# Graph attention on 8192 nodes: the weight products of the first block on GpSimd instead of VectorE

### What does this kernel compute?

```python
# x: (8192, 128), adj: (8192, 8192) of 0 and 1, W: (128, 128), a: (64, 1)
h = jnp.maximum(_layernorm(x), 0.0)
h = (h @ W).reshape(n, 4, 32)
src = jnp.einsum('nhd,d->nh', h, a[:32, 0])
dst = jnp.einsum('nhd,d->nh', h, a[32:, 0])
e = src[:, :, None] + dst.T[None, :, :]
e = jnp.where(e > 0, e, 0.2 * e)
e = jnp.where(adj[:, None, :] > 0, e, -9e15)
attn = softmax(e, axis=-1)
out = jnp.einsum('nhm,mhd->nhd', attn, h).reshape(n, 128)
x = x + _layernorm(out) * gamma + beta
```

### Which lines change?

In the first block the 28 products of `h` with the exponentials (14 groups of two, 128 x 528 fp32 elements each) are issued on GpSimd, in one loop after it has made the mean term, and no longer on VectorE; each pair still waits for the low parts of the group before. VectorE also makes the comparison of head 1 in steps 5, 21, 37 and 53, which ScalarE made before.

```diff
         def dve_signs(t):
 
-            return [0] if t % 2 == 0 or t % 8 == 7 or t < NT and t % 16 == 5 else [0, 1]
+            return [0] if t % 2 == 0 or t % 8 == 7 else [0, 1]
@@ GpSimd
                 nc.gpsimd.tensor_copy(mean_rows[64:96].rearrange("p h c -> p (h c)"), split[64:96, 1]).then_inc(mean_made, 1)
                 pool.sem_clear(pool_step)
+                pool.wait_ge(mean_made, 1)
+                pool.wait_ge(expU_negated, 2)
+                pool.wait_ge(h_copied, PSTEPS)
+                for g in range(FIRST_G, WSTEPS):
+                    pool.wait_ge(lo_made, 2 * g)
+                    for k, ex in enumerate((expU, expV)):
+                        nc.gpsimd.tensor_tensor(xl[k], haug[:, g * WG:(g + 1) * WG],
+                                                over(ex[:, g * WG:(g + 1) * WG, :], HA), ALU.mult).then_inc(scaled, 1)
@@ VectorE
                     if t == 0:
                         dve.wait_ge(hsum_made, 1)
-                    if g < WSTEPS and t % WG == 0:
-                        dve.wait_ge(lo_made, 2 * g)
-                        scale(g, xl)
                     if t + 1 < STEPS:
                         signs(t + 1)
```

### Where does the old version spend its time?

One profiled execution on the slowest core, in us unless ns is written; L12 is line 12 of the kernel. 1 busy time (PEld: TensorE's weight loads), 2 busy tenths in 40 slices (PEclk: granted clock), 3 DMA queues, 4 the chain that ended last, 5 costly groups with the idle time before them and its releaser, 6 DMA issues.

```text
span 1580.8 us, 55709 instructions
## 1 busy us (share of the span) xinstructions
PE 1527.6 (97%) x25067; PEld 1457.3 (92%) x25067; DVE 1532.2 (97%) x2049; ACT 1502.5 (95%) x1556; POOL 107.1 (7%) x94
## 2 busy tenths in 40 slices
PE   7788889999999999999999999999999999999996
PEld 7688888999999999999999999999999999999996
DVE  6799999999999999999999999999999999999997
ACT  5799999999999999999999999999999999999994
POOL 5310000010100101000000101001010101001010
PEclk7989999999999999999999999999999999999998
DMA  6578899999899999999998899899999989998861
GB/s 192 150 183 236 188 254 220 235 262 246 242 243 271 229 262 243 240 240 259 265 250 244 240 253 243 251 255 250 245 243 266 252 228 256 260 232 229 240 153 36
DMA packets 374705, 366.92 MB, mean 232 GB/s; under 512 B 276288, under 2 KB 301760, under 8 KB 374464
## 3 DMA queue, kind: packets, MB, share of 16 engines
q1 hardware_dynamic: 373424, 362.80, 87.1%
q10 hardware_dynamic: 1040, 0.52, 0.1%
HBM read 291.70 MB, written 4.46 MB: 187 GB/s over the span
## 4 chain that ended last, share of the span: by engine, by line
PE 83%; DVE 1%; ACT 0%; issue 0%; DVEq 0%; ACTq 0%
PE psum L1109 42%; PE psum L1106 26%; PE psum L1114 7%; PE psum L1112 7%; PE psum L1103 0%; DVE hbig L827 0%; ACT hbig L971 0%; DVE x_res L851 0%; DVE hbig L832 0%; DVE hbig L830 0%; DVE below L846 0%; DVE feat L846 0%; DVE hbig L840 0%; DVE below L840 0%; DVE feat L837 0%
## 5 line engine op out<-in xcount | busy, mean ns | idle before, releaser
L1109 PE MATMUL psum<-weights,maskB 128*128 128x132 f16 x12288 | 1404.1, 223 | 0.0
L1106 PE MATMUL psum<-weights,edge_cols 128*128 128x264 f16 x4096 | 1139.0, 278 | 28.1 <-DVE maskB L802 28.1
L1109 PEld LDWEIGHTS psum<-weights,maskB 128*128 128x128 fp8e4 x12288 | 1052.6, 98 | 66.5
L1114 PE MATMUL psum<-weights,maskB 128*128 128x66 f16 x4096 | 802.4, 196 | 0.0
L1112 PE MATMUL psum<-weights,maskB 128*128 128x66 f16 x4096 | 794.3, 194 | 0.0
L958 ACT ACTIVATE below<-s_first,steep 128x1024 fp8e4<-128x1024 f32 x676 | 708.8, 1143 | 12.9 <-DVE maskB L802 11.6
L958 ACT ACTIVATE below<-hbig,steep 128x1024 fp8e4<-128x1024 f32 x672 | 703.5, 1147 | 12.6 <-DVE maskB L802 11.4
L802 DVE TENSOR_TENSOR maskB<-below,edge_cols 128x2048 uint16<-128x2048 uint16 x512 | 627.5, 1226 | 16.1 <-PE psum L1114 10.8
L1106 PEld LDWEIGHTS psum<-weights,edge_cols 128*128 128x128 fp8e4 x4096 | 401.7, 98 | 29.7 <-issue 29.3
L1114 PEld LDWEIGHTS psum<-weights,maskB 128*128 128x128 fp8e4 x4096 | 400.3, 98 | 0.2 <-issue 0.2
L1112 PEld LDWEIGHTS psum<-weights,maskB 128*128 128x128 fp8e4 x4096 | 395.3, 97 | 0.0
(11 more groups left out here) (105 smaller groups left out, 380.6 us busy)
## 6 DMA issues: line engine op xcount, KB each, us to landing
region<-in_adj_dram SPq DMA_DIRECT2D x256, 1024.0 KB, 8.7
hbig<-sd_scratch SPq DMA_DIRECT2D x32, 256.0 KB, 7.1
s_first<-sd_scratch SPq DMA_DIRECT2D x24, 256.0 KB, 7.8
edge_cols<-region SPq DMA_TRANSPOSE x256, 5.0
x_res<-in_x_dram SPq DMA_DIRECT2D x8, 512.0 KB, 10.5
out_dram<-x_res SPq DMA_DIRECT2D x16, 256.0 KB, 7.9
weights<-in_x_dram SPq DMA_DIRECT2D x7, 512.0 KB, 7.1
weights<-in_x_dram ACTq DMA_DIRECT2D x1, 512.0 KB, 4.2
```

What stands on the lines that cost most here:

```text
L1106: nc.tensor.matmul(acc_u[it][:, ::2], edge_cols[:, group % 2, j, cols], weights_all[:, k, ::2], start=k == 0, stop=False, skip_group_check ...
L1109: nc.tensor.matmul(acc[it][:, h::H], maskB[:, t % NMASK, h, cols], w[:, h::H], start=False, stop=False, skip_group_check=True)
L1114: last = nc.tensor.matmul(acc[it][:, H - 1:2 * H:H], mB, w[:, H - 1::3 * H], start=False, stop=False, skip_group_check=True)
```

### How long did it take before?

| | |
|---|---|
| median of 3 runs | 1581.45 us (1579.29 to 1581.86) |
| the profiled execution | 1582.56 us, span 1580.8 us |
| busy in the span: TensorE / VectorE / ScalarE / GpSimd | 97% / 97% / 95% / 7% |
| 100 to 120 us: PE / DVE / ACT / POOL busy | 19.98 / 19.93 / 20.00 / 0.00 us |
| 160 to 200 us: PE / DVE / ACT / POOL busy | 34.94 / 39.90 / 38.76 / 0.00 us |
| 300 to 360 us: PE / DVE / ACT / POOL busy | 60.00 / 58.66 / 60.00 / 4.33 us |
| chain of waits that ended last | PE 83%, DVE 1% of the span |

### What did the forecast say?

The prediction took VectorE to bound the first steps: 34 us of standstills plus 3 for comparisons, less 19 for removed multiplications, some 18 us slower, and perhaps 3 more at the start. It expected 1601 us, range 1586 to 1615.

### Did it help?

Change in run time: +0.89%.

The changed kernel takes 1594.79 us (1591.64 to 1597.43), beside 1580.47 us before: the ratio is 1.0089, with a 95% interval from 1.0072 to 1.0106, that is 11 to 17 us slower. The profiled execution took 1592.43 us, with a span of 1590.8 us, 10.0 us more than before.

What follows compares the result with a forecast made beforehand.

Steps and rivals of the forecast that it cites:

- VectorE bounds the first steps, and what is lost there stays to the end: First steps: VectorE busy 39.90 of 40 us from 160 to 200 us; TensorE full only from 300 us.
- VectorE stands still while GpSimd works on SBUF: First block: each of GpSimd's 28 multiplications stops VectorE for 1.2 us, half of an addition's 2.43; 34 us in all.
- ScalarE does not bound here, and without the standstills 16 us would be gained: First steps: ScalarE loses four comparisons without bounding; if GpSimd's multiplications fit beside VectorE's work, 16 us gained, 1565 us.
- The four comparisons cost 3 us: First block: VectorE takes over four comparisons of 0.75 us each, adding 3 us.
- GpSimd's late start costs perhaps 3 us: Start: ScalarE's first product conversion waits until about 90 us, not 84.0, holding back its next comparisons; perhaps 3 us more.
- The sum: VectorE's account in the first block: 34 + 3 - 19, some 18 us slower, before the loss at the start.
- less 19: First block: 28 multiplications of 0.70 us taken from VectorE, about 19 us saved.

### Why the kernel became slower, and what the prediction had wrong

The main cause: VectorE stands still while GpSimd works on its products. Each of the 28 products on GpSimd makes VectorE stand still for 0.85 us, read from a pair of comparisons that takes 2.23 us in place of 1.41 and an edge conversion that takes 2.10 in place of 1.22, while VectorE itself had made a product in 0.67. VectorE sets the pace in the first block, so 0.85 put in place of 0.67 is a loss, although VectorE has fewer instructions. With GpSimd computing the same products into a spare buffer that nobody reads, beside VectorE's own, the kernel took 1609.56 us, 1.0132 to 1.0192 times the time before, and 16 steps took 6.8 us longer: 8 products of 0.85 us. With GpSimd's products cut to four elements, the waits left in place, it took 1577.75 us, 17 us less than the changed kernel.

The Trainium skill states such a rule in "SBUF — State Buffer", section "Who interferes with whom": GpSimd's SBUF port pair is VectorE's second one, and a VectorE instruction in a two-port mode, or one with two SBUF inputs beside a GpSimd instruction that reads SBUF, and the GpSimd instruction exclude each other for a whole instruction. The traces agree for the kinds with two inputs, mask (2.09 for 1.21 us) and product (a pair 2.21 for 1.33). Comparison (1.56 for 0.74) and edge conversion (2.10 for 1.22) stand still as well; in which mode they ran, the traces do not show.

The traces, cut at VectorE's own instructions, show where each kernel wins or loses (us; "steps begin" is VectorE's first comparison; the first group runs from there to the first pair of subtractions, the 13 groups from that pair to the last, the rest to the end of the span):

| what runs | steps begin | first group | 13 groups | rest |
|---|---|---|---|---|
| the kernel before | 77.5 | 13.3 | 166.7 | 1323.3 |
| the changed kernel | 76.7 | 16.2 | 173.8 | 1324.1 |
| both engines make the products | 80.0 | 15.0 | 188.8 | 1324.2 |
| GpSimd's products cut to four elements | 73.9 | 15.6 | 156.3 | 1327.7 |
| the four comparisons moved alone | 77.2 | 13.3 | 169.4 | 1323.1 |
| the products moved alone | 80.1 | 16.2 | 172.3 | 1327.3 |
| the first group back on VectorE | 73.9 | 13.3 | 173.8 | 1323.3 |

When the steps begin depends on work ahead of anything that the change or an experiment touches; the traces differ there by up to 6 us, and it is left out of the comparison. With both engines at the products the 13 groups take 22.1 us more than before, which is 26 products of 0.85 us.

Point by point:

- VectorE bounds the first steps, and what is lost there stays to the end: right. From the first comparison on, the profiled execution of the changed kernel takes 10.8 us more than that before: 2.9 us in the first group, 7.1 in the 13 groups after it, and 0.8 in all the rest.
- VectorE stands still while GpSimd works on SBUF: right in the mechanism, off in the size. The prediction took half of an addition of 1056 elements (2.43 us), 1.2 us, for a product of 528, 34 us for 28; the standstill measured 0.85, so 24 us. Scaling one instruction's time to another of a different form was the faulty step. With both operands read in full, in place of one repeated, the kernel took 1594.68 us, as the changed kernel, and the standstill was the same, so the repeated operand is not the reason; what is stays open.
- ScalarE does not bound here, and without the standstills 16 us would be gained: wrong. With the products cut to four elements the kernel was only 4 us faster than before. ScalarE was then busy for all of 160 us (100 to 260 us) and VectorE waited for it; at the change of blocks TensorE waited 3.6 us for ScalarE's copies. Before, ScalarE was busy for 156.9 of these 160 us, which left it little room. Of the some 12 us that were missing, some 8 are ScalarE's by an estimate: some 4 in the 13 groups (48.1 us for 16 steps in place of the 47 that VectorE's own account allows) and 4.4 in the rest. The others lie in the first group, where GpSimd's products still came late. This step did not enter the sum, which went by VectorE alone, but it sets what any relief of VectorE can bring here.
- The four comparisons cost 3 us: right. Moved alone they made the kernel 1.0021 times as long (1.0006 to 1.0036), about 3 us, and the 13 groups 2.7 us longer. With GpSimd's products in place, they cost nothing that could be measured: without them the kernel took 1594.40 us, beside 1594.79. In that profiled execution the 13 groups were 1.5 us shorter, but TensorE waited 2.9 us at the change of blocks for ScalarE's copies. ScalarE has the four comparisons to make there, which would explain the wait; it is not shown that they cause it.
- GpSimd's late start costs perhaps 3 us: right in kind, and not above what was measured. ScalarE waited 3.55 and 1.37 us for the first two products and VectorE 2.34 us for ScalarE. With the first group given back to VectorE the kernel took 1587.70 us, 1.0056 times the time before in place of 1.0089: some 5 us less, from 1 to 9. In the traces it is 3.7 us from the first comparison on: 2.9 in the first group, 0.8 in the rest.

The sum came out at 18 us plus 3 for the start; 1601 us was forecast, some 20 us above the time before, and 14 were measured. With the measured sizes the sum is 24 (not 34) plus 3, less 19, plus the 2.3 us of waiting at the start: 10 us, and the profiled executions differ by 10.8 from the first comparison on. So the one term that was mis-sized was 10 us too high, and the forecast was off by only 6: the 4 us that the medians have over the sum stand in none of its terms, and that they made up part of the error is luck.

Where these 4 us come from is not settled. The interval begins at 11 us. The two shorter executions of the changed kernel (1591.64 and 1592.43 us) had a mean granted clock of 0.986, the two longer ones (1597.15 and 1597.43) one of 0.981, and only one of the shorter ones has a trace. A later beginning of the steps, or a wait of TensorE at the change of blocks, could be part of it; neither was shown for the changed kernel.

### What carries over to other kernels?

Where VectorE sets the pace, work moved from it to GpSimd is free only if it leaves VectorE's instructions alone. Look in the timeline for a VectorE instruction that overlaps a GpSimd one and lasts longer than usual, and price the move by that standstill, not by GpSimd's idle share. Take the price from an instruction of the same size and form, or measure it with a copy of the work into a spare buffer. Then ask which engine is the next to be full: here ScalarE, at 156.9 of 160 us, would by the estimate above have eaten about half of the 16 us even if GpSimd had been free. And compare traces from a point that both kernels share, here VectorE's first comparison: it came between 73.86 and 80.12 us in the traces of this case.

### What did the runs show that was not expected?

- A product of 528 elements on GpSimd costs VectorE 0.85 us, while an addition of 1056 elements lasts 2.43 us, 2.9 times as long for twice the elements. The Trainium skill, "GPSIMD Engine Reference", section "3.1 Elementwise — side-by-side cycle accounting", puts an addition at about 2.6 cycles per element; with the 1.2 GHz of that page's specifications, 528 elements would be an estimate of 1.1 us. The 0.85 us of standstill is less; GpSimd's own span (1.5 us) can't decide it, as it may hold waiting as well.
- GpSimd seems to wait for VectorE as well: cut to four elements, its products still had spans of 1.75 us on average, while VectorE's comparisons and conversions beside them kept their usual 1.41 (for two) and 1.23 us. The trace does not name the wait.
- VectorE counts as busy while it stands still: 160.00 of 160 us with 162 instructions, against 159.59 with 191 before. The busy share did not show the loss; the mean duration of a group did (867 ns for 754).
